# A routed attention block: new orders of the calls on each engine, one copy of the codes, and the last output products between the last transposes

**Profiler page.** How to read it: one execution, slowest core, us unless ns; L and a number is a source line. 1 busy time by engine, 2 the same in 40 slices (tenths; PEclk the granted TensorE clock), 3 DMA queues, 4 the chain that set the end, 5 groups by cost and what they waited for, 6 DMA issues and landing times.

```text
span 2526.6 us, 66590 instructions
## 1 busy us (share of the span) xinstructions
PE 2301.6 (91%) x17506; PEld 1452.8 (57%) x17506; DVE 2022.2 (80%) x5459; ACT 2242.8 (89%) x6757; POOL 1748.9 (69%) x1803
## 2 busy tenths in 40 slices
PE   3899899998989999899998999989899998999997
PEld 2565565565656555566555565556566555666555
DVE  6789787888878888788887877978788887888974
ACT  3899899898989989899898998989899898999995
POOL 3777677776667767677676776767677676777773
PEclk9999999999999999999999999999999999999998
DMA  5222222222222222222232322222222223232220
GB/s 141 66 53 68 60 68 68 61 57 63 68 65 63 62 60 60 68 68 64 50 72 60 71 60 60 62 64 64 68 68 54 68 60 69 63 68 57 66 65 14
DMA packets 85298, 161.98 MB, mean 64 GB/s; under 512 B 21440, under 2 KB 47936, under 8 KB 84896
## 3 DMA queue, kind: packets, MB, share of 16 engines
q1 hardware_dynamic: 84896, 157.30, 27.0%
HBM read 14.61 MB, written 4.19 MB: 7 GB/s over the span
## 4 chain that ended last, share of the span: by engine, by line
PE 48%; ACT 18%; issue 14%; DVE 14%; POOL 1%; DVEq 1%; ACTq 1%; POOLq 0%
PE p_sum L440 10%; PE p_alt L440 9%; PE p_pt L468 5%; PE p_pt L457 5%; PE p_misc L483 3%; DVE merged L1030 3%; PE p_qk L408 3%; ACT cs L697 2%; DVE probs L1067 2%; PE p_qk L409 2%; ACT hT L703 2%; DVE prod_q L1019 2%; PE p_sum L448 2%; ACT later L710 2%; DVE neg_max L1038 2%
## 5 line engine op out<-in xcount | busy, mean ns | idle before, releaser
L1374 POOL TENSOR_SCALAR scaled<-exp,recip,wslot 128x128 f32<-128x128 f32 (+1 forms) x1024 | 504.7, 502 | 681.1 <-DVE recip L1046 681.1
L1356 POOL TENSOR_TENSOR prod_k<-k_sb,pair_cs 128x1024 f32<-128x1024 f32 x256 | 605.3, 2365 | 19.6 <-ACT k_sb L739 19.3
L1038 DVE TENSOR_REDUCE neg_max<-merged 128x4 f32<-128x1024 f32 (+1 forms) x512 | 474.1, 942 | 2.2
L440 PE MATMUL p_sum<-rot 64*128 64x256 f32 (+1 forms) x2048 | 426.1, 495 | 0.0
L440 PE MATMUL p_alt<-rot 64*128 64x512 f32 (+1 forms) x2048 | 417.2, 486 | 0.0
L1365 POOL TENSOR_TENSOR rot<-prod_q 128x512 f32<-128x512 f32 x256 | 325.9, 1273 | 25.9 <-DVE prod_q L1019 20.2
L1019 DVE TENSOR_TENSOR prod_q<-p_qk,pair_cs 128x1024 f32<-128x1024 f32 x256 | 311.3, 1216 | 36.9 <-PE p_qk L409 33.7
L1365 POOL TENSOR_TENSOR rot<-prod_k 128x512 f32<-128x512 f32 x256 | 325.7, 1272 | 18.7
L468 PE MATMUL p_pt<-probsT,v_sb 128*64 128x256 f32 (+1 forms) x2048 | 228.4, 345 | 118.8 <-ACT probsT L734 90.9
L457 PE MATMUL p_pt<-cst,probs 128*128 128x128 f32 x1536 | 271.0, 286 | 42.1 <-DVE probs L1067 28.4
L734 ACT ACTIVATE probsT<-p_pt 128x384 f32<-128x384 f32 x512 | 246.9, 482 | 68.4 <-PE p_pt L457 67.5
(11 more groups left out here) (155 smaller groups left out, 5015.7 us busy)
## 6 DMA issues: line engine op xcount, KB each, us to landing
pair_cs<-cs SPq DMA_DIRECT2D x1024, 128.0 KB, 2.3
code_pair<-code SPq DMA_DIRECT2D x512, 8.0 KB
x_ln<-in_L_attn_x_dram SPq DMA_DIRECT2D x32, 128.0 KB, 2.2
x_out<-in_L_attn_x_dram SPq DMA_DIRECT2D x32, 128.0 KB, 2.1
out_dram<-x_out SPq DMA_DIRECT2D x32, 128.0 KB, 2.2
wq_sb<-in_L_attn_wq_dram SPq DMA_DIRECT2D x1, 512.0 KB, 3.6
wo_sb<-in_L_attn_wo_dram SPq DMA_DIRECT2D x1, 512.0 KB, 4.4
cst<-shape_constants SPq DMA_DIRECT2D x1, 384.0 KB, 3.5
```

What stands on the lines that cost most here:

```text
L440: mm(to, q, key, start=(factor is code_pair), stop=False)
L1038: nc.vector.tensor_reduce(neg_max[:, m, to], merged[:, m, cols].rearrange("p (a j) -> p a j", a=4), AX.X, ALU.max, negate=True).then_inc(m ...
L1356: tt(prod_k[:, :, :].rearrange("p c (s i) -> p c s i", s=2), k_sb[:, kv % 2].rearrange("p c (o i) -> p c o i", o=1).broadcast_to([128, 2, ...
L1374: ts(scaled[:, r, cols], exp0[:, r, cols], recip0[:, r, n:n + 1], wslot[:, par, n, g, 0:1], ALU.mult, ALU.mult).then_inc(scaled_made, 1)
```

**Old kernel.**

- Time, median of 3 runs: 2527.05 us (2525.53 to 2529.64)
- The profiled execution: its time, its span: 2528.39 us, 2526.6 us
- TensorE busy: 2301.6 us, 91%
- ScalarE busy: 2242.8 us, 89%
- VectorE busy: 2022.2 us, 80%
- GpSimd busy: 1748.9 us, 69%
- Chain that ended last, by engine: PE 48%, ACT 18%, issue 14%, DVE 14%
- DMA, mean: 64 GB/s

**Task.**

```python
xn = layernorm(x)
q, k, v = heads(xn @ wq, 16), heads(xn @ wk, 4), heads(xn @ wv, 4)   # 64 wide
tk_vals, tk_idx = top_k(heads(xn @ wr, 16), 2)                       # of 4 nodes
tk_w = softmax(tk_vals)
member = one_hot(tk_idx, 4).sum(-2) > 0
pos = cumsum(member, over tokens) - member
for n in range(4):
    qr, kr = rotate(q, pos[..., n]), rotate(k, pos[..., n])
    s = where(causal & member[..., n] of the key, qr @ kr.T / 8, -1e9)
    outs[n] = softmax(s) @ v
y = (tk_w * outs[tk_idx]).sum(over the two)
g = (relu(s * W1 + b1) * W2).sum(-1) + b2       # with s = xn @ Win + bin, one value for each of 64
out = x + y @ wo + (g @ Wout + bout)
```

**Patch.**

`code` keeps one copy per sequence, the one-hot slots times 32768. The transfer of a pair's codes reads it twice, for the query and the key side of `code_pair`, and four memsets write a row of constants, 32768 on one side and -32768 on the other, once at the start, so that a match adds nothing and a mismatch -32768². In `finish`, the output products of the last sequence (`project_last`) stand between its transposes. On all five lists calls change places; the lists of `steps` are cut here to some of the places.

```diff
-        code = sb("code", [64, 2, 2, 2 * N], bf16)
+        code = sb("code", [64, 2, 2 * N], bf16)
...
# SP
-                    sp.wait_ge(code_made, 2 * b + 2)
+                    sp.wait_ge(code_made, b + 1)
+                both = lambda t: t.rearrange("p (o j) -> p o j", o=1).broadcast_to([ND, 2, 2 * N])
-                    sp.dma_start(code_pair[64 * h:64 * h + ND, r], code[ND * head:ND * head + ND, par]).then_inc(code_in[r], 16)
+                    sp.dma_start(code_pair[64 * h:64 * h + ND, r], both(code[ND * head:ND * head + ND, par])).then_inc(code_in[r], 16)
...
                 if more:
+                    replicate(b + 1, 0, 1 - par)
+                    replicate(b + 1, 1, 1 - par)
                     place(b + 1, 0, 1 - par)
-                    replicate(b + 1, 0, 1 - par)
-                place(b, 7, par)
-                place(b, 6, par)
-                if more:
                     place(b + 1, 1, 1 - par)
-                    replicate(b + 1, 1, 1 - par)
                     replicate(b + 1, 2, 1 - par)
...
# TensorE
+            def project_last(b, par, lo, hi):
+                if lo == 0:
+                    pe.wait_ge(out_read, b)
+                    pe.wait_ge(relu_made, HC * b + HC)
+                if hi > HC:
+                    pe.wait_ge(yT_made, HP * b + hi - HC)
+                for n in range(lo, hi):
+                    features, weights = (hT[:, n, :], w2_out[:, n, :]) if n < HC else (yT[:, par, n - HC, :], wo_sb[:, n - HC, :])
+                    last = mm(p_misc[:, 0:256], weights, features, start=(n == 0), stop=(n == HC + HP - 1))
+                if hi == HC + HP:
+                    last.then_inc(out_mm, 1)
...
             def steps(b, par, more, more2):
                 if not first(b):
                     mix_values(b - 1, 4, 1 - par, 10)
-                    scores(b - 1, 7, 2)
                     transpose_probs(b - 1, 10, 5)
                 scores(b, 0, 0)
...
                 scores(b, 0, 2)
-                if more:
-                    positions(b + 1, 1 - par)
                 scores(b, 1, 0)
-                if not first(b):
-                    transpose_probs(b - 1, 14, 7)
                 project_q(b, 3, par)
                 scores(b, 1, 1)
+                if not first(b):
+                    transpose_probs(b - 1, 14, 7)
                 scores(b, 1, 2)
...
-                scores(b, 7, 0)
-                if more:
-                    project_q(b + 1, 1, 1 - par)
-                scores(b, 7, 1)
                 if more2:
                     logits(b + 2, par)
                 if more:
+                    project_q(b + 1, 1, 1 - par)
+                scores(b, 7, 0)
+                scores(b, 7, 1)
+                if more:
                     project_k(b + 1, 1, 1 - par)
+                scores(b, 7, 2)
 
             def finish(b, par):
                 mix_values(b - 1, 4, 1 - par, 10)
-                scores(b - 1, 7, 2)
                 transpose_probs(b - 1, 10, 5)
+                project_last(b - 1, 1 - par, 0, 2)
                 transpose_probs(b - 1, 11, 5)
+                project_last(b - 1, 1 - par, 2, 5)
                 mix_values(b - 1, 5, 1 - par, 12)
...
                 mix_values(b - 1, 7, 1 - par, 16)
+                project_last(b - 1, 1 - par, 15, 16)
 
             body(pe, steps, prologue)
             finish(B, 0)
-            for part in range(3):
-                project_out(B - 1, (B - 1) % 2, part, False)
             transpose_out(B - 1)
...
# ScalarE
-                fn(code[:, par, 0, :], p_misc[0:64, :], ACT.Copy, scale=-1.0, bias=1.0).then_inc(code_made, 1)
-                fn(code[:, par, 1, :], p_misc[0:64, :], ACT.Copy, scale=-BIG).then_inc(code_made, 1)
+                fn(code[:, par], p_misc[0:64, :], ACT.Copy, scale=CODE).then_inc(code_made, 1)
...
             def steps(b, par, more, more2):
+                if not first(b):
+                    exps(b - 1, 14, 0)
                 keep_later(b, 0, 0)
...
                 keep_yT(b, 5, par)
-                exps(b, 14, 0)
...
# GpSimd
                 nc.gpsimd.memset(code_pair[:, :, :, :], 0.0).then_inc(zeroed, 1)
+                for n, (row, side, value) in enumerate(((32, 0, CODE), (96, 0, CODE), (32, 1, -CODE), (96, 1, -CODE))):
+                    pool.wait_ge(zeroed, n + 1)
+                    nc.gpsimd.memset(code_pair[row:row + 1, :, side, :], value).then_inc(zeroed, 1)
+                pool.wait_ge(zeroed, 5)
```

More of the change, by code:

```diff
@@ L16 @@
 BIG = 1.0e9
+CODE = 32768.0
 EPS = 1.0e-5
@@ L299, in steps @@
             def steps(b, par, more, more2):
+                place(b, 3, par)
+                place(b, 2, par)
+                replicate(b, 3, par)
+                place(b, 4, par)
+                place(b, 5, par)
+                replicate(b, 4, par)
+                replicate(b, 5, par)
+                place(b, 7, par)
                 if more2:
                     load_ln(b + 2, par)
[L302 to L307, removed]
                 replicate(b, 6, par)
-                place(b, 5, par)
+                place(b, 6, par)
                 replicate(b, 7, par)
                 if more:
+                    replicate(b + 1, 0, 1 - par)
+                    replicate(b + 1, 1, 1 - par)
                     place(b + 1, 0, 1 - par)
-                    replicate(b + 1, 0, 1 - par)
-                place(b, 7, par)
-                place(b, 6, par)
-                if more:
                     place(b + 1, 1, 1 - par)
-                    replicate(b + 1, 1, 1 - par)
                     replicate(b + 1, 2, 1 - par)
@@ L532, in steps @@
                 scores(b, 0, 2)
-                if more:
-                    positions(b + 1, 1 - par)
                 scores(b, 1, 0)
+                project_q(b, 3, par)
+                scores(b, 1, 1)
                 if not first(b):
                     transpose_probs(b - 1, 14, 7)
-                project_q(b, 3, par)
-                scores(b, 1, 1)
                 scores(b, 1, 2)
@@ L555, in steps @@
                 transpose_probs(b, 0, 0)
+                project_q(b, 4, par)
                 scores(b, 2, 2)
-                project_q(b, 5, par)
+                scores(b, 3, 0)
                 transpose_probs(b, 1, 0)
-                scores(b, 3, 0)
                 if more:
                     turn(b + 1, 1)
+                project_q(b, 5, par)
                 mix_values(b, 0, par, 2)
                 scores(b, 3, 1)
-                transpose_probs(b, 2, 1)
                 if more:
                     turn(b + 1, 2)
+                transpose_probs(b, 2, 1)
                 scores(b, 3, 2)
@@ L580, in steps @@
                 transpose_probs(b, 5, 2)
+                project_q(b, 7, par)
+                mix_values(b, 2, par, 6)
                 if not first(b):
                     project_out(b - 1, 1 - par, 0, more)
-                mix_values(b, 2, par, 6)
-                project_q(b, 7, par)
                 transpose_probs(b, 6, 3)
                 scores(b, 5, 0)
-                scores(b, 5, 1)
                 if not first(b):
                     project_out(b - 1, 1 - par, 1, more)
+                    project_out(b - 1, 1 - par, 2, more)
                 transpose_probs(b, 7, 3)
+                scores(b, 5, 1)
                 scores(b, 5, 2)
@@ L598, in steps @@
                     project_q(b + 1, 0, 1 - par)
-                scores(b, 6, 0)
                 if not first(b):
                     transpose_out(b - 1)
+                transpose_probs(b, 8, 4)
+                scores(b, 6, 0)
                 scores(b, 6, 1)
-                transpose_probs(b, 8, 4)
                 if more2:
@@ L614, in steps @@
                 if more:
+                    project_q(b + 1, 1, 1 - par)
+                scores(b, 7, 0)
+                scores(b, 7, 1)
+                if more:
                     project_k(b + 1, 1, 1 - par)
+                scores(b, 7, 2)
             def finish(b, par):
                 mix_values(b - 1, 4, 1 - par, 10)
-                scores(b - 1, 7, 2)
                 transpose_probs(b - 1, 10, 5)
+                project_last(b - 1, 1 - par, 0, 2)
                 transpose_probs(b - 1, 11, 5)
+                project_last(b - 1, 1 - par, 2, 5)
                 mix_values(b - 1, 5, 1 - par, 12)
                 transpose_probs(b - 1, 12, 6)
+                project_last(b - 1, 1 - par, 5, 7)
                 transpose_probs(b - 1, 13, 6)
+                project_last(b - 1, 1 - par, 7, 9)
                 mix_values(b - 1, 6, 1 - par, 14)
                 transpose_probs(b - 1, 14, 7)
+                project_last(b - 1, 1 - par, 9, 12)
                 transpose_probs(b - 1, 15, 7)
+                project_last(b - 1, 1 - par, 12, 15)
                 mix_values(b - 1, 7, 1 - par, 16)
+                project_last(b - 1, 1 - par, 15, 16)
             body(pe, steps, prologue)
             finish(B, 0)
-            for part in range(3):
```

(143 more changed lines are left out.)

22 lines of the change are left out of this document (10 added, 12 removed).

**After the run.** The edit cost 2.2% of the run time.

The changed kernel takes 2582.08 us (median of 4 runs, 2577.9 to 2590.13) against 2526.88 us: a ratio of 1.0221, 95% interval 1.0194 to 1.0248. It is slower by 55 us, far outside the range.

What follows compares the result with a forecast made beforehand. The prediction took TensorE to bound the kernel, busy 2301.6 of 2526.6 us. It summed 2527 - 32 (turns and entry) - 8 (end) - 4 (code copy) = 2483 us, between 2448 and 2525.

Steps and rivals of the forecast that it cites:

- the two jumps lie one after the other: Turn of the loop: last scores moved ahead of TensorE's jump let both jumps overlap, 2 to 2.5 us a turn, about 32 us.
- the 2.08 us: Turn of the loop: time TensorE spends on its jump before issuing the last scores of the old sequence.
- The other swaps: Call orders elsewhere, mostly swaps of neighbours: nothing net, but a wide range.
- strongest way to end slower: Each of 32 sequences: TensorE waits for a product or transpose ScalarE finishes later, 2 us each, about 2547 us; slower 0.10.
- The end: End of kernel: all but two of 32 output products, 9.86 us alone, move between the last transposes; 8 us off.
- The memsets: Start of kernel: four small memsets follow one of 3.5 us and should hide behind the weight loads.
- The copy of the codes that was dropped: ScalarE, each sequence: one of two code copies goes, 32 times 0.578 us, 18.5 us; counted as 4 us.

**Why the prediction was wrong, and what it had right.**

**The main cause is that the new orders lengthen the turn of the loop: TensorE starts it later, and VectorE gets a set of exponentials later, while the prediction had the turn become shorter.** The kernel takes 2582.1 us against 2526.9. By the traces, the 13 sequences that hold a turn took 1058.2 us instead of 1022.5: +35.7 of a difference of 52.2 us. Summed over 13 turns, TensorE's first matmul behind the jump comes 26.6 us later; 14.6 us of that come back, as the moved scores no longer stand behind it, and from the transposes of head 10 to those of head 13, for which VectorE waits for late exponentials, it takes 23.5 us more. Moving three calls back, all at the turn, turned the loss into a gain: with the last scores put back behind TensorE's jump, the exponentials of head 14 put back ahead of ScalarE's, and one product of VectorE put ahead of two searches for maxima, the kernel took 2511.2 us, a ratio of 0.9953 (0.9936 to 0.9970) to the kernel before, with 1021.4 us in those sequences. Put back one after another, and taken by the ratios to the kernel before, the exponentials brought 28 us (14.7 us of that are held subtractions, told below, that vanished at the same time), the scores then 4 us, inside the noise, and the product 35 us, the largest part. The product alone, with the other two left as changed, was not tried.

**The step that failed: "VectorE must merge these and find their maxima before its own jump, so the two jumps lie one after the other", and moving the scores lets them overlap, worth 32 us.** That move, on which 32 of the 44 us of the sum rested (for 14 turns and an entry; the trace has 13 turns), did the reverse. Alone, in the kernel before, it made it slower: 2550.6 against 2528.4 us; in the changed orders, with the exponentials put back, the kernel took 0.16% more with it than without, inside the intervals. The chain shows what ended last, and the scores did stand on it, but a second wait led the same way. VectorE's combination of head 12, also ahead of its jump, waits for TensorE's transposes of head 10, and these stand behind TensorE's jump in either order (1.56 us of waiting in a turn before, 3.08 after). Taking the scores out of the way left that wait. To ask what a move frees, one has to follow every wait of the engine that is to be freed up to the place where it should go on, not only the one that came last.

**What the move did instead.** The jump of TensorE took its time from the release of the last wait ahead of it, not from the end of its last matmul: 4.04 us from the end of VectorE's product, for which the last wait is, to the first matmul behind the jump in the kernel before, 4.13 us with both moves undone in the changed one, 4.10 us with VectorE's product put ahead as well, while the idle gap of TensorE varied from 1.8 to 3.2 us. When that product was put ahead of the two searches, the release came 1.63 us earlier, the last matmul only 0.52, and the first matmul behind the jump 1.66. Matmuls already issued run on meanwhile and hide a part. The moved scores brought a later wait ahead of the jump, for the merge of their pair's first part, and with that move alone the first matmul came 2.06 us later in the kernel before (medians of 9.86 against 7.80 us after the transposes of head 9; 9.83 in the changed kernel). The prediction took the 2.08 us that the chain shows as the jump's price and as a fixed one. The Trainium skill, "Runtime: NRT & Kernel Launch", section "Instruction fetch mechanics", says that a taken branch to a page that is not held makes the engine fetch it first; the 4 us are in accord with a fetch, but no run here shows the fetch itself.

**How much hangs on one such wait.** With the scores and the exponentials put back but VectorE's product still behind the two searches, the kernel took 2553.5 us; with the product ahead of them, 2511.2 us. By their ratios to the kernel before on their own chips that is 1.39%, 35 us. The wait was released 1.6 us earlier at each of 13 turns, 21 us; as much again is the clock. In the turns shown, where TensorE idled 3.24 us at the jump, the granted clock was then 0.50 of full speed, which is 1.2 GHz, and eight products took 1.55 us; where it idled 1.81 us the clock stayed at 1.00 and they took 0.87 us. From the first product to the end of the next head's transposes TensorE worked without a gap in both, for 5.27 and 2.87 us (medians of 13 turns) for the same work. Summed over the 13 turns, the first product comes 20.7 us earlier and this stretch takes 41.5 us instead of 62.7: 41.9 of the 43.1 us by which the two traces differ. The clock also fell at every turn of the kernel before, where TensorE idled 2.1 us at the jump (median), mostly some 12 us behind the first product; what makes it fall or stay was not worked out.

**The exponentials of head 14 were overlooked.** The prediction spoke only of TensorE's and VectorE's jumps. ScalarE has one too, 2.53 us in the turn shown, and a call moved behind it is late by that much. VectorE takes its list in order and waited 2.13 us in front of head 14's reciprocal, with head 13's combination behind it. That move alone cost 21 us in the kernel before, and 17 us in the changed one with the scores already put back. Putting it alone back in the changed kernel brought it from 2582.1 to 2553.5 us, but the held subtractions told below vanished too. The two moves do not add up: both together cost 21 us in the kernel before (2549.0 us), as each does alone.

**"The other swaps are mostly of neighbours; I give them nothing net."** A product and two searches for maxima on VectorE were such neighbours, and with the other two moves undone their order alone was worth 35 us. The others were not nothing either: in the kernel with the three calls put back, the 14 sequences between turns took 1041.4 us against 1053.9 in the kernel before, 12.5 us less, which no run splits further. The prediction's strongest way to end slower had the right kind, TensorE waiting for something that now comes later, but put it on every sequence and on ScalarE. It lay at the turns, and one of the late calls was VectorE's.

**The end was right.** 30 of the 32 last output products moved between the transposes, and the time from the last sequence's first score copy to the end went from 91.5 to 83.1 us: 8.4 us, forecast as 8. The size holds some luck. In the kernel before the first 16 of these products took 6.39 us and the other 16 only 3.62 us; the granted clock was 0.50 from 2513 to 2518 us and 0.96 from 2518 to 2523. So about 2.8 us of the 9.86 us were the clock, which the forecast left out. The last 30 us of the changed kernel ran at 1.00.

**The memsets were not hidden.** They did run inside GpSimd's wait for the weights, as forecast, but two small VectorE operations of the layer norm waited until one of them ended: 1.73 and 1.62 us instead of 0.17 each, 3.0 of the 3.8 us by which the loop began later. The Trainium skill, "SBUF — State Buffer", section "Who interferes with whom", says that VectorE's `tensor_scalar` can enter a mode that contends with GpSimd for a shared port; the trace agrees, with these two held and their neighbours of other kinds at 0.16 to 0.17 us.

**A loss that nobody forecast: about 15 us in VectorE's held subtractions.** In two of 32 sequences a subtraction with both inputs in SBUF took 5.34 and 5.25 us instead of 0.37 (median) and ended with GpSimd's last of three operations; these sequences were 8.1 and 6.6 us longer than their like. The same section of the Trainium skill names a VectorE instruction with two SBUF inputs as one that contends with a GpSimd instruction that reads SBUF, which agrees with these 5.34 and 5.25 us. The Trainium skill also says there, of VectorE's two-port modes, that whoever issues first gets the ports for the whole instruction; here VectorE was held over three GpSimd instructions in a row. No run tried this by itself: in all runs with the exponentials or the scores put back, the trace has none held, and the changed kernel's spread (2577.9 to 2590.1 us) may come from it; that is not shown.

**Not settled.** It is open why the exponentials alone cost 21 us in the kernel before, where the transposes of head 13 moved by 1.1 us at each of 13 turns, 14 us; by the sums over the turns the other 7 us lie behind those transposes. The copy of the codes that was dropped, forecast as 4 us, was not tried alone.

**What to carry to other kernels.**

At a loop's turn, look for the last wait ahead of each engine's jump, and move its producer earlier, or the waiting call behind the jump; work that the engine issues between that release and the first call behind the jump costs little (here twenty more matmuls made the 4.0 to 4.1 us into 4.4 to 4.8). Before moving a call to let two engines overlap, list every wait that the second engine still has ahead of the point, since the chain names only the one that came last. And when a small stall grows, read the granted clock behind it: here 1.1 us more of idle time at the jump (2.94 against 1.81, medians) went with 2.4 us more (5.27 against 2.87) for the same work of TensorE behind it.

**What the hardware showed that was not expected.**

A jump's visible gap on TensorE was 1.81 to 3.24 us in the turns shown, but the time from the release of the last wait to the first matmul was 4.0 to 4.1 us in the kernels without the moved scores. GpSimd's one-partition memsets, 7.36 us for four, held two VectorE operations on 4 columns for about ten times their length. A VectorE subtraction of 64 columns was held for 5.3 us over three GpSimd operations that followed each other without a gap, in 2 of 32 sequences.
